# Half-filled feature tiles of two token groups multiplied in one step

## What was changed

The last, 64 wide feature tile is no longer a step of each token group. Groups 0 and 1 share one step, and groups 2 and 3 another, each placed as the first step of the odd group. In it the even group's product goes to columns 0 to 63 of TensorE's array and partitions 0 to 63 of the bank, the odd group's to columns and partitions 64 to 127, with the same weights and different tokens. The result lies in `gu[1]`, and the down product of the odd group reads partitions 64 to 127 of it; for that the last 64 rows of `Wsd` are loaded a second time, to partitions 64 to 127. There are 22 steps in place of 24.

```diff
--- before.py
+++ after.py
@@ -1319,8 +1319,13 @@
 
         block = ctx.enter_context(nc.Block())
         GROUPS = [(n, min(n + 4, NT)) for n in range(0, NT, 4)]
-        STEPS = [(tg, f) for tg in range(len(GROUPS)) for f in range(FC)]
+
+        STEPS = [(tg, f) for tg in range(len(GROUPS)) for f in ([FC - 1] if tg % 2 else []) + list(range(FC - 1))]
         COUNT_AT = 7
+        HALF = FS - (FC - 1) * 128
+
+        def steps_to(tg):
+            return len([s for s in STEPS if s[0] <= tg])
 
         LAST = len(PARTS) - 1
 
@@ -1328,8 +1333,9 @@
             n0, n1 = PARTS[k]
             return (wide, rest)[k // 2][:, (k % 2) * 1024:(k % 2) * 1024 + (n1 - n0) * D]
 
-        def rows_of(f):
-            return min(128, FS - f * 128)
+        def width(tg, f):
+            n0, n1 = GROUPS[tg if f < FC - 1 else tg - 1]
+            return (n1 - n0) * 128
 
         @block.sync
         def _(sp):
@@ -1337,7 +1343,8 @@
                 (w_sup[:, :, 0, :], a["Wsg"].rearrange("(c k) f -> k c f", k=128)),
                 (w_sup[:, :, 1, :], a["Wsu"].rearrange("(c k) f -> k c f", k=128)),
                 (w_sdown[:, 0:FC - 1, :], a["Wsd"][0:(FC - 1) * 128].rearrange("(c k) n -> k c n", k=128)),
-                (w_sdown[0:rows_of(FC - 1), FC - 1, :], a["Wsd"][(FC - 1) * 128:FS]),
+                (w_sdown[0:HALF, FC - 1, :], a["Wsd"][(FC - 1) * 128:FS]),
+                (w_sdown[HALF:2 * HALF, FC - 1, :], a["Wsd"][(FC - 1) * 128:FS]),
             ):
                 sp.dma_start(dst, src).then_inc(loaded, 16)
             for q in range(W_BUFS):
@@ -1386,7 +1393,7 @@
             turn(LAST)
             m = route(LAST)
             m.then_inc(routed, 1)
-            pe.wait_ge(loaded, 4 * 16)
+            pe.wait_ge(loaded, 5 * 16)
 
             def up(s):
                 tg, f = STEPS[s]
@@ -1395,24 +1402,30 @@
                     pe.wait_ge(logits_ready, 1)
                 if s >= 2:
                     pe.wait_ge(gu_done, s - 1)
-                r, w = rows_of(f), (n1 - n0) * 128
                 for k in range(2):
+                    bank = (2 * (s % 2) + k) * 512
                     for c in range(2):
-                        m = pe.matmul(rest[0:r, (2 * (s % 2) + k) * 512:(2 * (s % 2) + k) * 512 + w],
-                                      w_sup[:, c, k, f * 128:f * 128 + r], hT[:, c, n0 * 128:n1 * 128],
-                                      start=(c == 0), stop=(c == 1))
+                        if f < FC - 1:
+                            m = pe.matmul(rest[:, bank:bank + (n1 - n0) * 128], w_sup[:, c, k, f * 128:(f + 1) * 128],
+                                          hT[:, c, n0 * 128:n1 * 128], start=(c == 0), stop=(c == 1))
+                            continue
+                        for i in range(2):
+                            m0, m1 = GROUPS[tg - 1 + i]
+                            m = pe.matmul(rest[HALF * i:HALF * (i + 1), bank:bank + (m1 - m0) * 128], w_sup[:, c, k, f * 128:FS],
+                                          hT[:, c, m0 * 128:m1 * 128], start=(c == 0), stop=(c == 1), skip_group_check=True)
                 m.then_inc(up_done, 1)
 
             def down(tg):
-                pe.wait_ge(gu_done, FC * (tg + 1))
+                pe.wait_ge(gu_done, steps_to(tg) if tg % 2 else steps_to(tg) + 1)
                 n0, n1 = GROUPS[tg]
                 for n in range(n0, n1):
                     if n >= 4:
                         pe.wait_ge(added, n - 3)
                     for f in range(FC):
-                        r = rows_of(f)
-                        m = pe.matmul(wide[:, (n % 4) * 512:(n % 4) * 512 + D], gu[tg % 2][0:r, f, (n - n0) * 128:(n - n0 + 1) * 128],
-                                      w_sdown[0:r, f], start=(f == 0), stop=(f == FC - 1))
+                        r = slice(0, 128) if f < FC - 1 else slice(HALF * (tg % 2), HALF * (tg % 2 + 1))
+                        m = pe.matmul(wide[:, (n % 4) * 512:(n % 4) * 512 + D],
+                                      gu[tg % 2 if f < FC - 1 else 1][r, f, (n - n0) * 128:(n - n0 + 1) * 128],
+                                      w_sdown[r, f], start=(f == 0), stop=(f == FC - 1))
                     m.then_inc(down_done, 1)
 
 
@@ -1426,9 +1439,9 @@
                 m.then_inc(counted, 1)
 
             for tg in range(len(GROUPS)):
-                for f in range(FC):
-                    up(FC * tg + f)
-                    if FC * tg + f == COUNT_AT:
+                for s in range(steps_to(tg - 1), steps_to(tg)):
+                    up(s)
+                    if s == COUNT_AT:
                         count()
                 if tg:
                     if tg == 1:
@@ -1464,7 +1477,7 @@
             take_turned(2)
             take_turned(LAST)
             for s, (tg, f) in enumerate(STEPS):
-                r, w = rows_of(f), (GROUPS[tg][1] - GROUPS[tg][0]) * 128
+                w = width(tg, f)
                 act.wait_ge(up_done, s + 1)
                 if s == 2:
                     act.wait_ge(top_ready, 1)
@@ -1472,7 +1485,7 @@
                     act.activation(sig[:], logits[:, :, E], ACT.Exp, scale=-1.0).then_inc(exp_done, 1)
                 if s >= 2:
                     act.wait_ge(gu_done, s - 1)
-                act.activation(act_g[s % 2][0:r, 0:w], rest[0:r, 1024 * (s % 2):1024 * (s % 2) + w], ACT.Silu).then_inc(silu_done, 1)
+                act.activation(act_g[s % 2][:, 0:w], rest[:, 1024 * (s % 2):1024 * (s % 2) + w], ACT.Silu).then_inc(silu_done, 1)
 
         @block.vector
         def _(dve):
@@ -1500,12 +1513,12 @@
             def silu_up(s):
 
                 tg, f = STEPS[s]
-                r, w = rows_of(f), (GROUPS[tg][1] - GROUPS[tg][0]) * 128
-                u_ps = rest[0:r, 1024 * (s % 2) + 512:1024 * (s % 2) + 512 + w]
+                w = width(tg, f)
+                u_ps = rest[:, 1024 * (s % 2) + 512:1024 * (s % 2) + 512 + w]
                 dve.wait_ge(silu_done, s + 1)
-                if f == 0 and tg >= 2:
+                if tg >= 2 and s == steps_to(tg - 1):
                     dve.wait_ge(down_done, GROUPS[tg - 2][1])
-                dve.tensor_tensor(gu[tg % 2][0:r, f, 0:w], u_ps, act_g[s % 2][0:r, 0:w], ALU.mult).then_inc(gu_done, 1)
+                dve.tensor_tensor(gu[tg % 2][:, f, 0:w], u_ps, act_g[s % 2][:, 0:w], ALU.mult).then_inc(gu_done, 1)
 
             def add_shared(tg):
                 for n in range(*GROUPS[tg]):
@@ -1550,8 +1563,8 @@
             dve.scalar_tensor_tensor(out=sh.place[:], in0=wide[:, 0:NT * E].rearrange("p (n e) -> p n e", e=E), scalar=1.0,
                                      in1=sel[:], op0=ALU.add, op1=ALU.mult).then_inc(place_ready, 1)
             for tg in range(1, len(GROUPS)):
-                for f in range(2 if tg == 1 else 0, FC):
-                    silu_up(FC * tg + f)
+                for s in range(max(steps_to(tg - 1), COUNT_AT + 1), steps_to(tg)):
+                    silu_up(s)
                 add_shared(tg - 1)
             add_shared(len(GROUPS) - 1)
```

## The program it belongs to

```python
E, K = (32, 4)
F, FS = (176, 704)
CAP = 32
...
x = hidden_states.reshape(-1, h)
...
shared = silu(x @ Wsg) * (x @ Wsu) @ Wsd
shared = shared * jax.nn.sigmoid(x @ Wse)
...
out = shared.at[tok].add(y_pair)
```

## Where the time went without the edit

| what | value |
|---|---|
| time, median of 3 runs | 1393.76 us (1390.97 to 1398.75) |
| the profiled execution's own time | 1392.53 us |
| its span in the profile | 1390.6 us |
| PE (TensorE matmul) busy | 1344.3 us, 97% |
| DVE (VectorE) busy | 856.2 us, 62% |
| ACT (ScalarE) busy | 715.6 us, 51% |
| gate and up products of the shared expert, L1401 | 192 instructions, 76.8 us busy |
| granted TensorE clock, mean | 0.995 |

### One profiled run, no edit

One profiled execution on the slowest core, in us unless ns is written; L12 is line 12 of the kernel. 1 busy time (PEld: TensorE's weight loads), 2 busy tenths in 40 slices (PEclk: granted clock), 3 DMA queues, 4 the chain that ended last, 5 costly groups with the idle time before them and its releaser, 6 DMA issues. The chain is left out here.

```text
span 1390.6 us, 65278 instructions
## 1 busy us (share of the span) xinstructions
PE 1344.3 (97%) x29884; PEld 913.0 (66%) x29887; DVE 856.2 (62%) x1414; ACT 715.6 (51%) x1086; POOL 511.6 (37%) x674
## 2 busy tenths in 40 slices
PE   4899999999999999999999999999999898999999
PEld 2536676767667676666767666676667677456558
DVE  6577666666666666666666666666666644611532
ACT  2536666655666566666666666666665543211014
POOL 2344444444444444444444444444444222100000
PEclk9999999999999999999999999999999999999999
DMA  7333333333333333333333333333331404700441
GB/s 135 67 68 70 70 70 70 71 75 76 75 75 71 71 72 70 75 78 75 84 79 71 70 70 70 70 70 70 70 70 48 115 3 121 193 0 0 128 127 54
DMA packets 250385, 104.85 MB, mean 75 GB/s; under 512 B 210240, under 2 KB 241792, under 8 KB 250112
## 3 DMA queue, kind: packets, MB, share of 16 engines
q1 hardware_dynamic: 241642, 95.90, 30.6%
q10 hardware_dynamic: 8470, 4.78, 1.4%
HBM read 95.73 MB, written 4.91 MB: 72 GB/s over the span
## 5 line engine op out<-in xcount | busy, mean ns | idle before, releaser
L786 ACT ACTIVATE a_pt<-score 128x896 f32<-128x896 f32 x384 | 352.4, 918 | 255.9 <-PE score L540 133.8
L540 PE MATMUL score<-a_q_max,a_kT 32*128 32x112 f32 x6144 | 440.5, 281 | 2.6 <-ACT a_pt L786 2.6
L521 PE MATMUL wide<-a_kT,a_q_cur 32*112 32x512 f32 (+1 forms) x1536 | 416.8, 619 | 6.8 <-ACT a_pt L786 6.0
L999 DVE TENSOR_REDUCE a_m_part<-wide 112x2 f32<-112x1024 f32 x256 | 312.6, 1221 | 175.5 <-PE wide L521 171.2
L540 PEld LDWEIGHTS score<-a_q_max,a_kT 32*128 32x128 f32 x6144 | 372.5, 186 | 5.5 <-ACT a_pt L786 3.5
L874 POOL TENSOR_TENSOR a_sq<-kc 128x512 f32<-128x512 f32 x192 | 217.9, 1135 | 351.0 <-ACT kc L800 282.5
L595 PE MATMUL acc<-a_pt,a_v 128*32 128x56 f32 x12288 | 232.3, 216 | 2.1 <-issue 1.5
L521 PEld LDWEIGHTS wide<-a_kT,a_q_cur 32*112 32x112 f32 x1536 | 105.3, 170 | 178.8 <-issue 149.3
L1001 DVE TENSOR_REDUCE a_m_part<-wide 112x2 f32<-112x920 f32 x128 | 142.6, 1114 | 124.1 <-PE wide L530 124.1
L595 PEld LDWEIGHTS acc<-a_pt,a_v 128*32 128x32 f32 x12288 | 174.6, 110 | 45.8 <-issue 2.3
L497 PE MATMUL key<-wv,a_yT 128*32 128x256 f32 x3008 | 200.9, 379 | 0.0
(11 more groups left out here) (243 smaller groups left out, 1576.9 us busy)
## 6 DMA issues: line engine op xcount, KB each, us to landing
a_r_wide<-a_r_rows SPq DMA_DIRECT2D x256, 175.8 KB
y<-in_ctx_dram SPq DMA_DIRECT2D x126, 184.0 KB
w_up<-in_Wg_dram SPq DMA_DIRECT2D x12, 352.0 KB, 6.5
w_up<-in_Wu_dram SPq DMA_DIRECT2D x12, 352.0 KB, 7.6
w_down<-in_Wd_dram SPq DMA_DIRECT2D x12, 352.0 KB
a_r_rows<-a_r SPq DMA_DIRECT2D x96, 23.2 KB, 1.7
y<-in_ctx_dram SPq DMA_DIRECT2D x126, 1.5 KB
y<-in_ctx_dram SPq DMA_DIRECT2D x126, 2.0 KB
```

The costliest lines, as they stand in the source:

```text
L521: m = pe.matmul(ps[0:PR, j % 2, 0:w], q_cur[n.par][r, g, :], kT[n.par][g][r, c * BANK:c * BANK + w], start=True, stop=True)
L540: m = pe.matmul(score[:, j % 2, k * PR:(k + 1) * PR], kT[it.par][g][r, t * 128:(t + 1) * 128], q_max[g][r, 0, :], start=True, stop=(t < KT ...
L786: act.activation(pt[e % 2][:].rearrange("p j k q -> p j (k q)"), score[:, :, 0:4 * PR], ACT.Exp).then_inc(probs_done, 1)
L999: ins = dve.tensor_reduce(m_part[g][0:PR, pairs, c], ps[0:PR], AX.X, ALU.max)
```

## On the chip

The edit saved 0.5% of the run time.

The changed kernel takes 1385.93 us (median, 1384.64 to 1388.55) against 1393.2 us for the kernel before, timed beside it: a ratio of 0.995, with a 95% interval of 0.9936 to 0.9964. That is 7.3 us less, with the interval reaching from 5.0 to 8.9 us. The profiled execution took 1385.28 us, with a span of 1383.5 us.

The account below looks back on a forecast made before the run. TensorE was taken to bound the shared expert; 3.50 + 3.50 - 1.70 = 5.30 us saved, taken as 5.1 us after some 0.1 us a step for filling and handing over, gave 1388.7 us, range 1385.5 to 1393.5.

Parts of the forecast that it names:

- TensorE bounds the stretch: From 1203.52 us to the shared expert's end TensorE hardly waits, one idle time of 0.20 us; ScalarE and VectorE only follow.
- The sum of the prediction: Shared expert's gate and up steps: groups 0 and 2 lose 3.50 us each, group 3 adds 1.70 us; 5.30 us, taken as 5.1.
- the term for handing over: In the shared expert's gate and up steps, filling and handing over may cost some 0.1 us a step.
- The rival of the prediction: Paired steps: 64-wide tiles run one after the other, 7.0 us a step; time stays about 1393.8 or 1394.5 us; no separate chance.

## Review

### Why the time fell, and where the prediction was right or wrong

**The main cause is the overlap of the two column halves.** With the two halves put on one and the same 64-column tile, and everything else as in the changed kernel, the paired steps took 7.01 and 5.31 us. Side by side they take 3.59 and 3.57 us. The stretch from the first paired step to the gather took 101.75 us without the overlap and 96.60 us with it: 5.15 us. The kernel before took 102.63 us there. The whole times go the same way, but by less. Timed together, the kernel with both halves on one tile took 1388.86 us and the changed one 1387.30 us, 1.6 us less; the changed kernel's first timing, 1385.93 us, would make it 2.9 us. From the traces it should be 3.5 us, the 5.15 us less the 1.6 us of the clock fall told below; the rest is open. The Trainium skill says in "TensorEngine Tiling (Array Packing)", Tiling Modes, that different tiles can execute their weight loads and products in parallel. The trace agrees: the weight loads of the first paired step come in twos, and 16 instructions of 512 columns take 3.59 us, where 8 took 3.67 us.

**That TensorE bounds the stretch: right.** In the changed kernel the only wait of TensorE from the first paired step to the last down product is 0.21 us, and a saving on it comes through whole: 6.03 us in the stretch up to the gather, in each of the three traces.

**The sum of the prediction: right in its form, wrong in the term for handing over.** It took 3.50 us for each of two dropped half-filled steps, less 1.70 us since the small step of group 3 becomes a large one, less some 0.2 us for filling and handing over: 5.1 us. Measured were 3.66 + 3.67 - 1.61 us, and 0.31 us more in the down products, 6.03 us. What it had wrong is the handing over: it took 0.1 us a step as a cost, where the change saves some 0.8 us. The average over all steps of a group hid that. It gave every step 3.50 us, since the products of half-filled tiles are about as long as the others. But a full step takes 3.45 us (17.27 us for five) and the half-filled one took 3.67 us, the difference of 20.94 and 17.27 us. With the last tile computed 128 wide, so that these steps had no 64-wide tile, the group took 20.71 us, and the whole stretch 101.46 us, 1.17 us less than before. That is the price of four excursions, into the 64-wide shape and back, 0.29 us each on average.

The two excursions that the changed kernel keeps are cheaper. By full steps of 3.45 us and narrow ones of 1.75 us (8.74 us for five), the change saves 3.45 + 3.45 - 1.70 = 5.20 us of columns. Taken from 101.46 us that would leave 96.26 us, and the changed kernel took 96.60 us, so its two excursions cost 0.34 us together. The other 0.83 us of the gain are the excursions saved. Both paired steps stand where going in costs little: before the first TensorE waits for VectorE anyway (0.21 us, and 0.20 us in the kernel with the 128-wide tile), and the second comes right behind a product of 64 rows, where the shape changed before too. That this is the reason is an inference from the order; no run moved the steps only for it. The Trainium skill, "TensorEngine Tiling (Array Packing)", Key Properties, says that changing the tiling mode, and not just the tile, drains TensorE. The trace agrees: behind the paired step the weight load of the next step stands 0.81 us idle, where the loads of full steps stand 0.24 us idle each.

**The rival of the prediction, that two 64-wide tiles run one after the other and nothing is gained, is refuted.** Even its price would have been a little off: with the halves one after the other, the stretch was still 0.88 us shorter than before. The 0.83 us of excursions saved, an estimate from the sums above, are nearly all of it.

**The place of the paired step was not priced in the prediction, and is worth 3.44 us.** The down products of the even group follow the odd group's steps at once and need the paired step's product. With it in the last place TensorE waited 1.51 and 1.43 us for Silu and product, and the stretch took 100.04 us. The other 0.5 us are not attributed. In the first place five more steps hide the wait.

**A later clock fall took back 1.6 to 1.7 us, and the prediction had no term for it.** In all three traces of the changed kernel TensorE was granted 1.2 GHz for some 3.4 us at the start of the gather, behind 1.94 us without work. The gather products took 25.97 to 26.03 us against 24.35 us. The same 1.94 us stand in the second trace of the kernel before, and both its traces kept 2.4 GHz. So did the kernel with both halves on one tile, which has the same instructions as the changed one. Why the clock fell is open. With it the change is worth about 4.3 to 4.4 us in the traces.

**The rest of the 7.3 us, some 2.9 us, lies ahead of the change in the traces, and its cause is open.** In three traces of the changed kernel the first paired step began at 1200.83, 1203.09 and 1201.82 us, and in two of the kernel before the step at that place began at 1203.64 and 1203.52 us. The kernel with the paired step last, equal to the changed one in its code up to there, came at 1204.58 us, and the one with the 128-wide tile, whose steps up to there are those of the kernel before, at 1201.56 us. So 2 to 3.75 us come and go in code that is the same, with a stretch at 1.2 GHz at the first gate and up steps that differs in length (granted clock 0.83 to 0.93 over the same 21.75 us). But that this is all chance was not shown. The second comparison of the unchanged pair, 1387.30 us against 1392.88 us, gave 5.6 us. The kernels with both halves on one tile, with the 128-wide tile and with the paired step last fell by 4.0, 2.7 and 3.3 us, where their traces account for some 0.8, 1.2 and 0.8 us. In all five comparisons the time fell by 1 to 3 us more than the stretch and the gather give, and in three of them (7.3, 4.0 and 3.3 us) what they give lies outside the 95% interval.

**That the forecast of 1388.7 us came within 2.8 us of the measured median is partly luck.** Its 5.1 us are 0.9 us too few for the stretch, it had no term for the 1.6 us lost at the gather, and none for the 2.9 us ahead of the stretch. 1385.93 us lies near the low end of its range, 1385.5 us.

### What to carry to other kernels

Two products that fill half of the array's columns each can share a step at the price of one, if they go to different column halves, even with different moving operands of full length. Look at the starts of weight loads around tiles of another shape: an excursion cost up to some 0.3 us here on top of its columns, and less behind a wait or another change of shape, so fewer of them save time too. Put a joined step where its consumer is farthest away; the same step in the last place gave back more than half of the gain in its stretch, 3.44 of 6.03 us. And compare whole times as well as stretches: here they differ by 1 to 3 us that the stretches don't explain.

### What the runs showed of the hardware

- 128x64 tiles overlap nearly fully: 16 instructions of 512 columns in 3.59 us against 7.01 us on one tile.
- A change of tile shape costs TensorE time: 1.17 us for four excursions from 128 to 64 columns and back, but by estimate only 0.34 us for the two of the changed kernel, one of them behind a wait and one behind a product of 64 rows. The down products change from 128 to 64 rows and back for every token tile, and one takes 2.96 us (1253.49 to 1265.32 for four). Twelve instructions at 0.2185 us, from the 40 of 256 columns that take 8.74 us in group 3, would take 2.62 us. So about 0.34 us a token tile, or some 5 us over 14, may lie there; this is an estimate that wasn't tried.
- The same idle time, 1.94 us, between the same work, was followed by 1.2 GHz in four traces and by 2.4 GHz in four others (in one of these the first product behind it is missing from the trace). All three traces of the changed kernel fell and both of the kernel before did not; the other kernels have one trace each. So a saving may come with a lower clock later on and lose a part of itself there, here 1.6 us; that the saving caused it was not shown.
